# A windowed-attention and expert layer on one core: masks moved from TensorE to VectorE, norm roots from VectorE to ScalarE, shift rows placed by DMA

## The chip, the core and the metric

The kernel runs on one core of one Trainium2 chip. The metric is device time in microseconds (us), the median of the runs of one program. A profile is one profiled execution of the same program, taken by the hardware profiler.

The engines are called by their names in the profile: PE is TensorE (matmuls), PEld its weight loads, DVE is VectorE, ACT is ScalarE, POOL is GpSimd and SP is SyncE, which here only issues DMAs.

## The reference

The input x is 32 sequences of 256 tokens with 128 features. Two residual stages follow each other; the change touches the first one.

```python
x = x + layernorm(attention(layernorm(x)))          # stage 1: 16 heads of 8, causal, window of 128
x = x + layernorm(ffn(layernorm(x)))                # stage 2: 8 experts of capacity 160, overflow MLP

def attention(h):
    q, k, v = h @ Wq.T, h @ Wk.T, h @ Wv.T          # 16 heads of 8
    q, k = rotary(q), rotary(k)
    s = q @ k.T / sqrt(8)                           # 256 x 256 for each head
    s = where((j > i) | (j < i - 127), -inf, s)     # a row sees itself and the 127 before it
    return softmax(s) @ v @ Wo.T + bo

def layernorm(x):
    return (x - mean(x)) / sqrt(var(x) + 1e-5)
```

All data are float32.

## The kernel before

**Stages.** Stage 1 goes over the 32 sequences, one to a step; stage 2 (lines 1152 to 1531) is untouched by the change but for one table load. Each engine runs its own program in order, and semaphores join them. A step n of stage 1 works on several sequences at once: scores and softmax of sequence n, row maxima of n + 1, transposes of keys and queries of n + 2, projection and rotary of n + 3, the first norm of n + 4 and n + 5, output projection of n - 1, and the two norms after it of n - 2 and n - 3. The order is written out by hand in one `step` for each engine (SP L392, DVE L621, POOL L929, ACT L1100, PE L1411) and runs from n = -5 to 35; `steady` (L1534) puts n = 4 to 24 in a loop.

**Units.** A sequence has 256 queries in two halves and 16 heads in four groups g of four. A unit u = 3g + k, from 0 to 11, is one 128 x 512 score tile: k = 0 is the first query half of a group (four heads by 128 keys), k = 1 and 2 are the second half, two heads by 256 keys each. In PE's step, units follow each other: at place u stand the scores of unit u of sequence n, the maxima scores of unit u + 2 of sequence n + 1 (for u of 10 and 11 units 0 and 1 of n + 2), and then other matmuls.

**Row maxima.** `max_scores` (L1297) makes, for each unit, two matmuls into one of two PSUM banks `ps_a`: first the mask (the identity times `mask_sb`, bf16, L1311), then queries times keys on top of it (L1312). The keys stand in `k_diag`, block-diagonal over the heads, so that one matmul serves several heads. `row_max` (L453) on DVE takes the maximum over the keys, negated, into `neg_max` (L466). With two banks, `max_scores(u)` waits until `row_max(u - 2)` is through (L1303), and `row_max(u)` waits for `max_scores(u)`.

**The shift.** The negated maxima are added to the scores inside the score matmul: `aug` holds for each token and head 32 numbers (query or key in high and low parts, and in slots 24 and 25 the shift in two parts against ones on the key side). POOL's `shift` (L877) writes the negated maxima of a half (groups 0 and 1, or 2 and 3) into the slots of `aug`, PE's `q_T_shifted` (L1288) transposes the whole `aug` of that half again (four 128 x 128 transposes through `aug_T`, L1260), ACT's `evict_q` (L1059) copies 128 x 512 to `qT`, and SP's `spread_q` (L382) places it block-diagonally into `q_diag` with four DMAs, for which it waits until the scores of the sequence before no longer read that half. The same queries were transposed once before without a shift, for the maxima (`q_T`, L1279, evicted by `evict_q_max`, L1053). `spread_k` (L372) places the keys with four DMAs for each half. SP's order in a step is: queries half 1 of n, keys half 0 of n + 2, queries half 0 of n + 1, keys half 1 of n + 2.

**The bank `ps_w`.** Transposes of `aug`, the projection to q, k and v (`qkv`, L1247) and the transpose of the normed input all go through the two banks `ps_w`, so each waits until the one before is evicted; `qkv(n + 3, 1)` waits for `evict_q(n, 1)` (L1256).

**Norm roots.** DVE takes mean and variance of up to six 128-token tiles in a step (`norm_stats_of`, `norm_aggregate`) and then 1/sqrt(var + eps) in `rsqrt` (L82): an integer first guess in three instructions (L87, L90, L93) and three Newton rounds of three (L97, L100, L103), all on 128 x 6 numbers, one waiting for the other. Row maxima of units 7, 8 and 9 and `divide` (L468) stand between them. `norm_rsqrt` ends with the bias `ln_b` (L524), which releases ACT's `scale_x` and `scale_xn2`. After it come `row_max` 10, `norm_residual`, `row_max` 11, `add_residual`, `row_max` 0 of n + 2, `attn_out` and `row_max` 1.

Of the kernel before, what the change touches and what calls it, by code (L numbers as in the profile page):

```python
# [56 lines left out]
MAGIC = 1597463007.0  # L57
# [24 lines left out]
def rsqrt(nc, st, var, y, h, t, between=None):  # L82


    v = nc.vector
    other = between or (lambda k: None)
    st.did(v.tensor_scalar(h, var, EPS, None, ALU.add))  # L87
    other(0)
    st.wait()
    st.did(v.tensor_scalar(t.bitcast(I32), h.bitcast(I32), 1, None, ALU.arith_shift_right))  # L90
    other(1)
    st.wait()
    st.did(v.tensor_scalar(y.bitcast(I32), t.bitcast(I32), -1.0, MAGIC, ALU.mult, ALU.add))  # L93
    other(2)
    for k in range(3):
        st.wait()
        st.did(v.tensor_tensor(t, y, y, ALU.mult))  # L97
        other(3 * k + 3)
        st.wait()
        st.did(v.scalar_tensor_tensor(t, t, -0.5, h, ALU.mult, ALU.mult))  # L100
        other(3 * k + 4)
        st.wait()
        st.did(v.scalar_tensor_tensor(y, t, 1.5, y, ALU.add, ALU.mult))  # L103
        other(3 * k + 5)
    st.wait()


RSQRT_STEPS = 12
# [8 lines left out]
def settle(eng, passed):  # L117


    eng.sem_inc(passed, 1)  # L120
# [9 lines left out]
def layer_kernel(nc, x, w_qkvo, bo, cos, sin, masks, eye, router_w, router_b, w1, b1, w2, b2,  # L130
                 ow1, ob1, ow2, ob2, tri, rank_table, tokens, idx_init, out, slot_tok, x1_dram):
    ctx = ExitStack()
    with ctx:
# [58 lines left out]
        ln_t = sb("ln_t", [P, LNS], held=phase1)  # L192
        xnT = sb("xnT", [P, T], held=phase1)
# [72 lines left out]
        norms_step = sem("norms_step")  # L266
        stats_ready = sem("stats_ready")
# [16 lines left out]
        qt_shifted = sem("qt_shifted")  # L284
# [4 lines left out]
        qT_ready = sem("qT_ready")  # L289
# [53 lines left out]
        NORMS = 2 * LNS + RSQRT_STEPS + TT  # L343
# [13 lines left out]
        def _(sp):  # L357
# [24 lines left out]
            def spread_q(b, half):  # L382

                sp.wait_ge(qT_ready, 2 * b + half + 1)
                settle(sp, sp_passed)
                wait(sp, s_done, NU * (b - 1) + NU // 2 * (half + 1))
                for c in range(HG):
                    q = slice(32 * c, 32 * c + 32)
                    sp.dma_start(q_diag[q, 2 * half:2 * half + 2, c, :].bitcast(F32),
                                 qT[q, 2 * half:2 * half + 2].bitcast(F32)).then_inc(q_spread[half], 16)  # L390

            def step(n, par, has):  # L392
                if has(n):
                    spread_q(n, 1)
# [1215 lines left out]
```

## Time and profile before

| | us |
|---|---|
| median of 3 runs | 851.59 |
| lowest and highest run | 850.78, 852.34 |
| profiled execution, its own time | 848.64 |
| span of its instructions | 846.9 |
| PE busy | 757.2 (89% of the span) |
| DVE busy | 660.0 (78%) |
| ACT busy | 551.0 (65%) |
| POOL busy | 482.6 (57%) |

The span reaches from the first to the last instruction; the profiled execution's time has 1.7 us more around it. Busy time is the union of an engine's instruction spans, so pipelined instructions that overlap count once. Matmul ends are modelled, and some matmul records are missing from the trace.

### The profile page before, as it was taken

Reading aid. Unit: us, or ns where it says so; the run is one execution under the profiler, and the core shown is the slowest. Engines: PE = TensorE matmul, PEld = TensorE weight load, DVE = VectorE, ACT = ScalarE, POOL = GpSimd, SP = SyncE. Lnnn points to the kernel's source line nnn. Section 1 sums busy time; section 2 is a strip of 40 time slices with the busy share of each in tenths; the row PEclk is TensorE's granted clock in tenths of the full one; section 3 lists DMA queues with packets and bytes.
Section 4 is the critical chain, followed back from the end, with each engine's and each line's share of the span. In section 5 each row is a group of like instructions: output and inputs, shape, how many; then the busy total and the mean of one; then the engine's idle time right before and its main releaser. Section 6 shows DMA issues by size and latency. Waiting matters only on the chain.

```text
span 846.9 us, 20715 instructions
## 1 busy us (share of the span) xinstructions
PE 757.2 (89%) x5572; PEld 497.2 (59%) x5652; DVE 660.0 (78%) x2059; ACT 551.0 (65%) x1214; POOL 482.6 (57%) x820
## 2 busy tenths in 40 slices
PE   1689999999999999999999999999997679999790
PEld 0356656666666666666665666666654367777690
DVE  8688788888888888888888888888997456755651
ACT  1367777777777777777777777777766314444661
POOL 6255665666565566556665555665655577764033
PEclk9999999999999999999999999999999879999996
DMA  8222222222222222222222222222221198122120
GB/s 238 64 65 65 60 52 61 54 52 53 59 56 56 59 53 50 54 57 50 50 56 56 59 54 58 53 52 60 54 51 27 26 150 228 47 50 62 31 77 17
DMA packets 68496, 54.47 MB, mean 64 GB/s; under 512 B 12576, under 2 KB 63520, under 8 KB 68448
## 3 DMA queue, kind: packets, MB, share of 16 engines
q1 hardware_dynamic: 63456, 48.75, 25.1%
q10 hardware_dynamic: 1872, 3.80, 1.6%
q0 software_dynamic: 3120, 1.35, 0.9%
q8 instruction: 21, 0.34, 0.2%
q14 instruction: 27, 0.22, 0.1%
HBM read 11.24 MB, written 9.08 MB: 24 GB/s over the span
## 4 chain that ended last, share of the span: by engine, by line
PE 45%; DVE 33%; issue 14%; ACT 4%; DVEq 1%; POOL 1%; ACTq 0%; DMA 0%; SPq 0%; POOLq 0%
DVE neg_max L466 8%; PE ps_w L1257 7%; PE ps_s L1407 6%; PE ps_a L1312 5%; PE ps_s L1326 4%; PE ps_a L1311 4%; DVE ln_h L87 3%; PE ps_w L1397 3%; DVE ln_t L100 3%; PE ps_a L1397 3%; DVE ln_t L97 3%; PE ps_o L1336 3%; DVE ln_y L103 2%; DVE rope_c L446 2%; DVE ln_mv L510 2%
## 5 line engine op out<-in xcount | busy, mean ns | idle before, releaser
L466 DVE TENSOR_REDUCE neg_max<-ps_a 128x2 f32<-128x512 f32 (+1 forms) x384 | 262.2, 684 | 66.1 <-PE ps_a L1312 65.9
L1077 ACT ACTIVATE probs<-ps_s 128x512 f32<-128x512 f32 x384 | 235.1, 613 | 50.5 <-PE ps_s L1326 47.7
L1312 PE MATMUL ps_a<-k_diag,qT_max 128*128 128x512 f32 x384 | 225.3, 587 | 5.0 <-DVE neg_max L466 5.0
L903 POOL TENSOR_SCALAR_AFFINE_SELECT probs<-probs 128x512 f32<-128x512 f32 x256 | 156.9, 637 | 75.9 <-ACT probs L1077 75.8
L1326 PE MATMUL ps_s<-q_diag,kT 128*128 128x512 f32 x384 | 186.7, 488 | 0.5 <-ACT probs L1077 0.5
L913 POOL TENSOR_SCALAR_AFFINE_SELECT probs<-probs 128x512 f32<-128x512 f32 x128 | 81.7, 639 | 96.3 <-ACT probs L1077 92.0
L1311 PE MATMUL ps_a<-mask_sb,eye_b 128*128 128x512 bf16 x304 | 119.3, 392 | 18.7 <-DVE neg_max L466 12.6
L1264 PEld LDWEIGHTS ps_w<-eye_r,aug 128*128 128x128 f32 x768 | 84.3, 141 | 26.4 <-issue 9.6
L1311 PEld LDWEIGHTS ps_a<-mask_sb,eye_b 128*128 128x128 bf16 x384 | 36.9, 96 | 104.2 <-DVE neg_max L466 54.5
L1264 PE MATMUL ps_w<-eye_r,aug 128*128 128x128 f32 x768 | 93.1, 245 | 3.6 <-ACT v_raw L1032 2.5
L1326 PEld LDWEIGHTS ps_s<-q_diag,kT 128*128 128x128 f32 x384 | 72.2, 188 | 20.3 <-issue 13.1
L1336 PE MATMUL ps_o<-probs,v_aug 128*32 128x256 f32 x1024 | 81.8, 391 | 0.0
L1312 PEld LDWEIGHTS ps_a<-k_diag,qT_max 128*128 128x128 f32 x384 | 77.6, 202 | 0.7 <-issue 0.7
L918 POOL DMA_INDIRECT slot_tok<-tok_id,slot_i x64 | 63.7, 995 | 19.4 <-issue 19.1
L1056 ACT CAST qT_max<-ps_w 128x512 fp32r<-128x512 f32 x64 | 38.5, 602 | 54.2 <-PE ps_w L1264 54.2
L1407 PEld LDWEIGHTS ps_s<-ow_sb,hid 128*128 128x128 f32 x512 | 63.9, 204 | 6.2 <-issue 5.7
L1407 PE MATMUL ps_s<-ow_sb,hid 128*128 128x128 f32 x512 | 64.2, 288 | 0.0
L1257 PE MATMUL ps_w<-w_sb,xnT 128*128 128x384 f32 x128 | 61.1, 564 | 3.0 <-ACT xnT L1027 0.9
L1081 ACT COPY oT<-ps_o 128x256 f32<-128x256 f32 x128 | 48.2, 377 | 20.3 <-PE ps_o L1341 19.6
L1097 ACT ACTIVATE hid<-ps_w,ob_sb 128x512 f32<-128x512 f32 x32 | 21.6, 685 | 47.7 <-PE ps_w L1397 47.1
L1050 ACT CAST kT<-ps_w 128x512 fp32r<-128x512 f32 x64 | 37.4, 586 | 23.1 <-PE ps_w L1264 23.1
L1341 PE MATMUL ps_o<-probs,v_aug 128*32 128x128 f32 x1024 | 51.4, 273 | 0.0
(138 smaller groups left out, 1329.1 us busy)
## 6 DMA issues: line engine op xcount, KB each, us to landing
k_diag<-kT SPq DMA_DIRECT2D x256, 64.0 KB, 2.0
q_diag<-qT SPq DMA_DIRECT2D x256, 64.0 KB, 2.0
x_dram<-x_sb SPq DMA_DIRECT2D x1, 4096.0 KB
out_x<-fin SPq DMA_DIRECT2D x16, 256.0 KB
w_sb<-in_w SPq DMA_DIRECT2D x8, 256.0 KB, 5.2
slot_tok<-tok_id,slot_i POOLq DMA_INDIRECT x64
probs<-in_masks SPq DMA_DIRECT2D x1, 512.0 KB, 3.9
ow_sb<-in_ow SPq DMA_DIRECT2D x2, 256.0 KB, 3.3
```

The costliest lines, as they stand in the source:

```text
L466: v.tensor_reduce(o, i, AX.X, ALU.max, negate=True).then_inc(max_done, 1)
L903: last = gp.affine_select(out=d, in_=d, compare_op=ALU.is_ge, fill=zero, base=1 - a, pattern=[[0, HG], [3 - 2 * a, P]], channel_multiplier ...
L913: gp.affine_select(out=d, in_=d, compare_op=ALU.is_ge, fill=zero, base=0, pattern=[[0, HG], [1, P]], channel_multiplier=-1)
L918: gp.indirect_dma_start(out=slot_tok, out_offset=bass.IndirectOffsetOnAxis(ap=slot_i[:, t:t + 1], axis=0), in_=tok_id[:, t:t + 1], in_offs ...
L1077: s.activation(o, i, ACT.Exp, scale=SM_SCALE).then_inc(exp_done, 1)
L1257: mm(ps_w[:, t, 0:3 * D], xnT[:, t * P:(t + 1) * P], w_sb[:, 0:3 * D])\
L1264: last = tr(w_flat[:, g * T + t * P:g * T + t * P + P].bitcast(F32R), aug[par][:, t, first + HG * g:first + HG * g + HG, :] .rearrange("p ...
L1311: mm(bank, eye_b[:], mask_sb[:, min(k, 1), :], start=True, stop=False)
L1312: mm(bank, q, keys, start=False, stop=True).then_inc(sa_done, 1)
L1326: mm(ps_s[u % 2][:], keys, q).then_inc(s_done, 1)
L1336: mm(ps_o[q, 0:T], v_aug[par][:, 0, HG * g + c, :], probs[g % 2][:, c, 1:3].rearrange("p a q -> p (a q)"), start=True, stop=False, tile_po ...
L1407: last = mm(y_bank[par][:, c * D:(c + 1) * D], hid[par][:, m, c * P:(c + 1) * P], ow2_sb[:, m, :], start=(m == 0), stop=(m == HC - 1))
```

## The change

On PE, the mask matmul and its accumulation stay only for k = 0 units (4 of 12). For k = 1 and 2 the score tile has no mask in it; DVE's `row_max` makes two `tensor_tensor_reduce` of 128 x 256 in place of one reduction of 128 x 512: each adds the bf16 mask, negates, writes the result back to the PSUM bank and gives the minimum as one number for each row.

The norm root starts on ACT: Ln of variance + eps, then Exp of -0.5 times it, in the step's places 6 and 7. DVE makes one Newton round of three instructions after `row_max` 9 (the first before, the others behind `row_max` 10). ACT loads one table set that holds Ln and Exp ahead of stage 1, and one with Sqrt ahead of stage 2.

The negated maxima no longer go into `aug`. POOL writes them to a small `neg_parts` (128 x 16 for each half and token tile), PE transposes those alone (two transposes for each half instead of four), ACT copies 16 x 256 to `negT`, and SP places them with two more DMAs of 8 KB into partitions 24 and 25 of `q_diag`. The queries themselves go to `q_diag` (24 rows of each 32) from the one transpose made for the maxima, with the same four DMAs. `aug` is one buffer instead of three, `qT` is three instead of two single ones. POOL no longer clears the shift slots in each step.

```diff
-def rsqrt(nc, st, var, y, h, t, between=None):
...
-RSQRT_STEPS = 12
+NEWTON = 3
...
-        aug = [sb(f"aug{i}", [P, TT, 2 * NH, SLOT], F32R, held=phase1) for i in range(RING)]
+        aug = sb("aug", [P, TT, 2 * NH, SLOT], F32R, held=phase1)
...
-        qT_max = sb("qT_max", [P, G, T], F32R, held=phase1)
-        qT = sb("qT", [P, G, T], F32R, held=phase1)
+        qT = [sb(f"qT{i}", [P, G, T], F32R, held=phase1) for i in range(RING)]
+        neg_parts = sb("neg_parts", [P, 2, TT, 2, NH // 2], F32R, held=phase1)
+        negT = sb("negT", [NH, 2, T], F32R, held=phase1)
...
-            def spread_q(b, half):
-
-                sp.wait_ge(qT_ready, 2 * b + half + 1)
+            def spread_q(b, i, half):
+
+                sp.wait_ge(qtmax_ready, 2 * b + half + 1)
                 settle(sp, sp_passed)
                 wait(sp, s_done, NU * (b - 1) + NU // 2 * (half + 1))
                 for c in range(HG):
-                    q = slice(32 * c, 32 * c + 32)
+                    q = slice(32 * c, 32 * c + 24)
                     sp.dma_start(q_diag[q, 2 * half:2 * half + 2, c, :].bitcast(F32),
-                                 qT[q, 2 * half:2 * half + 2].bitcast(F32)).then_inc(q_spread[half], 16)
+                                 qT[i][q, 2 * half:2 * half + 2].bitcast(F32)).then_inc(q_spread[half], 16)
+
+            def shift_rows(b, half):
+
+                sp.wait_ge(negT_ready, 2 * b + half + 1)
+                settle(sp, sp_passed)
+                wait(sp, s_done, NU * (b - 1) + NU // 2 * (half + 1))
+                for a in range(2):
+                    sp.dma_start(q_diag[24 + a:25 + a, 2 * half:2 * half + 2, :, :].bitcast(F32),
+                                 negT[NH // 2 * a:NH // 2 * (a + 1), half, :].bitcast(F32))\
+                        .then_inc(shift_in[half], 16)
 
             def step(n, par, has):
                 if has(n):
-                    spread_q(n, 1)
+                    spread_q(n, par, 1)
+                    shift_rows(n, 1)
                 if has(n + 2):
                     spread_k(n + 2, (par + 2) % RING, 0)
                 if has(n + 1):
-                    spread_q(n + 1, 0)
+                    spread_q(n + 1, (par + 1) % RING, 0)
+                    shift_rows(n + 1, 0)
                 if has(n + 2):
                     spread_k(n + 2, (par + 2) % RING, 1)
...
                 if k == 0:
-                    o = neg_max[:, 0, HG * g:HG * g + HG]
-                    i = ps_a[u % 2][:].rearrange("p (h k) -> p h k", h=HG)
-                else:
-                    o = neg_max[:, 1, HG * g + 2 * (k - 1):HG * g + 2 * k]
-                    i = ps_a[u % 2][:].rearrange("p (h k) -> p h k", h=2)
-                v.tensor_reduce(o, i, AX.X, ALU.max, negate=True).then_inc(max_done, 1)
+                    v.tensor_reduce(neg_max[:, 0, HG * g:HG * g + HG],
+                                    ps_a[u % 2][:].rearrange("p (h k) -> p h k", h=HG),
+                                    AX.X, ALU.max, negate=True).then_inc(max_done, 1)
+                    return
+                settle(dve, dve_passed)
+                for c in range(2):
+                    i = ps_a[u % 2][:, c * T:(c + 1) * T]
+                    h = HG * g + 2 * (k - 1) + c
+                    last = v.tensor_tensor_reduce(i, i, mask_sb[:, 1, 0:T], -1.0, -NEG, ALU.add, ALU.min,
+                                                  neg_max[:, 1, h:h + 1])
+                last.then_inc(max_done, 1)
...
+            def norm_newton(n, has, st, parts, k):
...
+                    dve.wait_ge(ln_root, 2 * n + 12)
...
+                    st.did(v.scalar_tensor_tensor(ln_t[:, cs], ln_h[:, cs], -0.5, ln_h[:, cs],
+                                                  ALU.mult, ALU.mult))
...
+                    st.did(v.scalar_tensor_tensor(ln_t[:, cs], ln_mv[:, cs, 1], EPS, ln_t[:, cs],
+                                                  ALU.add, ALU.mult))
...
+                    st.did(v.scalar_tensor_tensor(ln_y[:, cs], ln_t[:, cs], 1.5, ln_h[:, cs],
+                                                  ALU.add, ALU.mult))
...
+                for k in range(3):
+                    if has(n + 1):
+                        row_max(n + 1, 7 + k)
...
+                    if has(n - 1) and k == 1:
                         divide(n - 1, 1)
                 if parts:
-                    norm_rsqrt(n, has, st, parts, between)
...
+                    norm_newton(n, has, st, parts, 0)
                 if has(n + 1):
                     row_max(n + 1, 10)
...
+                if parts:
+                    norm_newton(n, has, st, parts, 1)
+                    norm_newton(n, has, st, parts, 2)
+                    norm_newton(n, has, st, parts, 3)
...
-                gp.memset(a[:, :, 0:NH, 24:26].bitcast(F32), 0.0).then_inc(aug_ready, 1)
...
-                st.did(gp.tensor_copy(aug[par][:, :, h, 24], neg_max[:, :, h]))
+                st.did(gp.tensor_copy(neg_parts[:, half, :, 0], neg_max[:, :, h]))
...
-            def evict_q(b, half):
-
-                act.wait_ge(qt_shifted, 2 * b + half + 1)
-                wait(act, q_spread[half], 16 * HG * b)
-                s.copy(qT[:, 2 * half:2 * half + 2, :],
-                       ps_w[:, half].rearrange("p (g t) -> p g t", t=T)).then_inc(qT_ready, 1)
+            def evict_neg(b, half):
+
+                act.wait_ge(neg_psum, 2 * b + half + 1)
+                wait(act, shift_in[half], 32 * b)
+                s.copy(negT[:, half, :], ps_w[0:NH, half, 0:T]).then_inc(negT_ready, 1)
...
+            def norm_log(n, cs):
+
+                act.wait_ge(norms_step, (n + 5) * NORMS + 2 * LNS)
+                s.activation(ln_log[:, cs], ln_mv[:, cs, 1], ACT.Ln, bias=eps_sb[:, 0:1])\
+                    .then_inc(ln_root, 1)
+
+            def norm_root(n, cs):
+
+                act.wait_ge(ln_root, 2 * n + 11)
+                s.activation(ln_h[:, cs], ln_log[:, cs], ACT.Exp, scale=-0.5).then_inc(ln_root, 1)
...
                     if has(n):
                         exps(n, u)
+                    if cs and u == 6:
+                        norm_log(n, cs)
+                    if cs and u == 7:
+                        norm_root(n, cs)
...
+            act.preload_act_table_set("natural_log_exp_and_others")
             steady(act, step)
...
+            act.preload_act_table_set("sqrt_and_others")
...
-            def q_T_shifted(b, par, half):
+            def neg_T(b, half):
+
                 pe.wait_ge(shift_step, 4 * b + 2 * half + 2)
...
-                aug_T(par, 0, half).then_inc(qt_shifted, 1)
+                for t in range(TT):
+                    last = tr(ps_w[0:NH, half, t * P:(t + 1) * P].bitcast(F32R),
+                              neg_parts[:, half, t].rearrange("p a h -> p (a h)"), eye_r[:])
+                last.then_inc(neg_psum, 1)
...
-                mm(bank, eye_b[:], mask_sb[:, min(k, 1), :], start=True, stop=False)
-                mm(bank, q, keys, start=False, stop=True).then_inc(sa_done, 1)
+                if k == 0:
+                    mm(bank, eye_b[:], mask_sb[:, 0, :], start=True, stop=False)
+                mm(bank, q, keys, start=k > 0, stop=True).then_inc(sa_done, 1)
...
                 if u in (0, 6):
                     pe.wait_ge(q_spread[u // 6], 16 * HG * (b + 1))
+                    pe.wait_ge(shift_in[u // 6], 32 * (b + 1))
```

## Rows read from the trace of the kernel before

**Rows 1.** Busy tenths of two engines in 40 equal slices of the span.

```profile
PE   1689999999999999999999999999997679999790
...
DVE  8688788888888888888888888888997456755651
```

**Rows 2.** Timeline of VectorE: the rotary product (L446) of sequences 3 and 31.

```profile
55.23 0.68 DVE L446 TENSOR_TENSOR rope_c<-ps_w,cos_sb 128x512 f32<-128x512 f32 x1
...
592.48 0.68 DVE L446 TENSOR_TENSOR rope_c<-ps_w,cos_sb 128x512 f32<-128x512 f32 x1
```

**Rows 3.** One period in two stretches: length, busy us of each engine (instructions), clock, DMA.

```profile
302.31:312.35 10.04, 9.38 (x84) 6.07 (x77) 9.54 (x30) 6.63 (x14) 7.16 (x13) 1.00 0.22 52
312.35:321.80 9.45, 9.34 (x72) 5.85 (x73) 7.22 (x22) 8.18 (x21) 4.44 (x9) 1.00 0.24 56
```

**Rows 4.** Chain of waits in that period, pieces on TensorE: start, us, what.

```profile
313.01 0.29 PE ps_w L1264 x4
...
313.60 0.27 PE ps_a L1311
...
320.69 0.23 PE ps_a L1311
```

**Rows 5.** Timeline of VectorE from the first stretch on: start, us, instruction.

```profile
302.31 0.68 DVE L446 TENSOR_TENSOR rope_c<-ps_w,cos_sb 128x512 f32<-128x512 f32 x1
302.90 0.42 DVE L447 TENSOR_TENSOR rope_s<-ps_w,sin_sb 128x256 f32<-128x256 f32 x1
303.23 0.42 DVE L449 TENSOR_TENSOR rope_s<-ps_w,sin_sb 128x256 f32<-128x256 f32 x1
...
305.36 0.50 DVE L510 BATCH_NORM_AGGREGATE ln_mv<-ln_st 128x2 f32<-128x6 f32 x6
306.04 0.61 DVE L87 TENSOR_SCALAR ln_h<-ln_mv 128x6 f32<-128x6 f32 x1 [0.18 <-DVE ln_mv L510]
...
307.14 0.68 DVE L466 TENSOR_REDUCE neg_max<-ps_a 128x2 f32<-128x512 f32 x1
307.75 0.15 DVE L93 TENSOR_SCALAR ln_y<-ln_t 128x6 int32<-128x6 int32 x1
...
309.03 0.69 DVE L466 TENSOR_REDUCE neg_max<-ps_a 128x2 f32<-128x512 f32 x1
...
310.13 0.15 DVE L97 TENSOR_TENSOR ln_t<-ln_y 128x6 f32<-128x6 f32 x1
...
311.64 0.69 DVE L466 TENSOR_REDUCE neg_max<-ps_a 128x4 f32<-128x512 f32 x1
...
312.64 0.17 DVE L524 SCALAR_TENSOR_TENSOR ln_b<-ln_mv,ln_y 128x6 f32<-128x6 f32 x1
```

**Rows 6.** Groups by line and shape: count | busy us, mean ns | idle before.

```profile
L100 DVE SCALAR_TENSOR_TENSOR ln_t<-ln_t,ln_h 128x6 f32<-128x6 f32 x72 | 20.9, 291 | 1.6
...
L1156 ACT ACTIVATE y_h<-y_mv,eps_sb 128x4 f32<-128x4 f32 x16 | 4.7, 293 | 15.4 <-DVE y_mv L721 15.4
```

**Rows 7.** Start and end of stage 1: VectorE's root twice, and ScalarE's table load.

```profile
6.06 4.01 DVE L87 TENSOR_SCALAR ln_h<-ln_mv 128x2 f32<-128x2 f32 x1
...
9.34 1.28 ACT L1010 ACT_TABLE_LOAD   x1 [0.94 <-issue]
...
648.18 0.17 DVE L87 TENSOR_SCALAR ln_h<-ln_mv 128x4 f32<-128x4 f32 x1
...
653.13 0.61 DVE L524 SCALAR_TENSOR_TENSOR ln_b<-ln_mv,ln_y 128x4 f32<-128x4 f32 x1
```

**Rows 8.** SP's queue around the period's middle, one landing, and the scores that wait.

```profile
31.43 2.04 DMA k_diag<-kT
...
306.69 2.51 SPq L379 DMA_DIRECT2D k_diag<-kT  x4
309.79 2.50 SPq L389 DMA_DIRECT2D q_diag<-qT  x4
...
316.64 0.69 PE L1326 MATMUL ps_s<-q_diag,kT 128*128 128x512 f32 x1
```

More of the change, by code:

```diff
@@ L56 @@
 EPS = 1e-5
-MAGIC = 1597463007.0
 LAST = 2 * N
@@ L79, in wait @@
             settle(self.eng, plain)
-def rsqrt(nc, st, var, y, h, t, between=None):
[L85 to L105, printed above, removed]
-RSQRT_STEPS = 12
+NEWTON = 3
 EARLY = 29
@@ L283, in layer_kernel @@
         qt_done = sem("qt_done")
-        qt_shifted = sem("qt_shifted")
+        neg_psum = sem("neg_psum")
+        shift_in = [sem(f"shift_in{i}") for i in range(2)]
         qtmax_ready = sem("qtmax_ready")
@@ L663, in step @@
                     norm_aggregate(st, parts)
[L665 to L668 removed]
+                for k in range(3):
+                    if has(n + 1):
+                        row_max(n + 1, 7 + k)
                         if mark:
[L670 removed]
+                            route_mark(0, 3 + k)
                         if place:
[L672 to L673 removed]
+                            route_slot(0, 4 + k)
+                    if has(n - 1) and k == 1:
                         divide(n - 1, 1)
                 if parts:
[L677 to L680 removed]
+                    norm_newton(n, has, st, parts, 0)
                 if has(n + 1):
@@ L873, in low_parts, with shift @@
                 gp.tensor_tensor(a[:, :, NH:, 8:16], rope[:, :, NH:],
-                                 a[:, :, NH:, 0:8].bitcast(F32), ALU.subtract)
-                gp.memset(a[:, :, 0:NH, 24:26].bitcast(F32), 0.0).then_inc(aug_ready, 1)
-            def shift(b, par, half):
+                                 a[:, :, NH:, 0:8].bitcast(F32), ALU.subtract).then_inc(aug_ready, 1)
+            def shift(b, half):
                 pool.wait_ge(max_done, NU * b + NU // 2 * (half + 1))
+                wait(pool, neg_psum, 2 * b + half - 1)
                 settle(pool, pool_passed)
@@ L940, in step @@
                 if has(n + 1):
-                    shift(n + 1, (par + 1) % RING, 0)
+                    shift(n + 1, 0)
                 if has(n + 3):
@@ L1033, in evict_v, with high_parts @@
                     .then_inc(vraw_ready, 1)
-            def high_parts(b, par, part):
-                a = aug[par]
+            def high_parts(b, part):
+                a = aug
                 if part == 0:
-                    if isinstance(b, int) and b < RING:
-                        act.wait_ge(ones_ready, b + 1)
+                    if isinstance(b, int) and b == 0:
+                        act.wait_ge(ones_ready, 1)
+                    wait(act, qt_done, 2 * b)
                     act.wait_ge(rope_ready, b + 1)
@@ L1098, in hidden_relu, with norm_cols @@
                                  bias=ob1_sb[:, m:m + 1]).then_inc(hid_ready, 1)
+            def norm_cols(n, has):
+                q = [q for q, b in ((0, n + 5), (1, n - 2), (2, n - 3)) if has(b)]
+                return slice(q[0] * TT, q[-1] * TT + TT) if q else None
+            def norm_log(n, cs):
[5 more added lines that the diff above has]
+                s.activation(ln_h[:, cs], ln_log[:, cs], ACT.Exp, scale=-0.5).then_inc(ln_root, 1)
             def step(n, par, has):
                 i2 = (par + 2) % RING
+                cs = norm_cols(n, has)
                 for u in range(NU):
@@ L1255, in qkv, with aug_T @@
                 else:
-                    pe.wait_ge(qT_ready, 2 * b - 4)
+                    pe.wait_ge(negT_ready, 2 * b - 4)
                 mm(ps_w[:, t, 0:3 * D], xnT[:, t * P:(t + 1) * P], w_sb[:, 0:3 * D])\
                     .then_inc(qkv_done, 1)
-            def aug_T(par, first, half):
+            def aug_T(first, half):
                 for g in (2 * half, 2 * half + 1):
```

114 lines of the change are left out of this document (57 added, 57 removed).

## The prediction

> **What bounds the kernel now.** I began with the busy shares in slices: PE stands at 9 of 10 from slice 3 to slice 30 and DVE at 8, then both fall [rows 1]. So stage 1, three quarters of the time, is what can move, and two engines are near full in it at once. The second view is the start of one instruction that comes once a sequence: the rotary product of sequence 3 starts at 55.23 and that of sequence 31 at 592.48 [rows 2], so a period is 537.25 / 28 = 19.19 us. Third, I split one period of 19.49 us where the chain of waits changes engine [rows 3]. In the first stretch (10.04 us) DVE is busy 9.54 and PE 9.38: the chain runs through DVE's rotary, divide, aggregates, root and row maxima 5 to 9. In the second (9.45 us) PE is busy 9.34 and DVE 7.22: the chain runs through PE, with one step over ACT's eviction of the shifted queries. The reader is to see that PE is busy for 18.72 of 19.49 us over both and DVE for 16.76: relief on DVE alone would gain some 0.8 us before PE closes the gap, and relief on PE alone would leave the first stretch at DVE's length. The change relieves both; what decides is how much of it DVE's masked maximum takes back.
>
> **PE, step by step.** Eight of twelve mask matmuls go. One holds the chain for 0.23 to 0.27 us [rows 4]; I take 0.23, as the weight load of the score matmul, until now covered by the mask matmul, must hide behind the matmul before it. That is 8 x 0.23 = 1.84. The second transposes take 0.29 for four [rows 4]; two remain in each half, which saves 2 x 0.145 = 0.29. Four masks and one half fall in each stretch, so PE needs 9.38 - 0.92 - 0.15 = 8.31 in the first and 9.34 - 0.92 - 0.15 = 8.27 in the second, 16.6 together.
>
> **DVE, the root.** The instructions from the first guess to the third round fill the gaps between row maxima 7, 8 and 9: 306.04 to 307.14, 307.75 to 309.03 and 310.13 to 311.64 [rows 5], which is 1.10 + 1.28 + 1.51 = 3.89 us, all in the first stretch. In their place come three Newton instructions, and the bias stays; they stand behind row maximum 9, so they fall in the second stretch, where 0.4 us of the old root stood (from 312.35 until the next maximum, just behind the bias at 312.64 [rows 5]). Their nearest row means 0.29 us each [rows 6], so 4 x 0.29 - 0.4 = 0.8 us more (between 0.2 us each and the 0.61 of the slow ones, as at 306.04 [rows 5]: 0.4 to 2.0). Ln and Exp on ACT, some 0.3 us each [rows 6], come after the exponentials of places 6 and 7 while DVE is at maxima 8 and 9, and ACT gives back two evictions of 128 x 512 for 16 x 256; it is busy 14.81 of 19.49 us [rows 3], and stays at about that. They cost nothing as long as ACT reaches place 7 before DVE ends maximum 9; without that cover they would cost 0.6 us a step.
>
> **DVE, the masked maximum.** This is the unknown. Now one reduction of 512 elements takes 0.61 start to start (307.14 to 307.75 [rows 5]). Afterwards a unit is two two-input passes of 256 from PSUM, each with one number a row as a second result. The same pass without that result is the rotary's half, 0.33 start to start (302.90 to 303.23 [rows 5]), so below 2 x 0.33 = 0.66 a pair can hardly go. Above, passes and small results that don't overlap at all would cost 2 x (0.42 + 0.15) [rows 5] and 0.05 for the semaphore step in front, 1.19. I price the second result like the small aggregates, six in 0.50 us or 0.07 apart [rows 5], which gives 2 x (0.33 + 0.07) + 0.05 = 0.85, and take P = 0.90, since TensorE waits for the last result's end. That is nearer the lower end, as the rotary half has the new pass's very shape and source. Eight units a step pay 0.29 each, 2.3 us: three in the first stretch (5, 7, 8), five in the second (10, 11, 1, 2, 4).
>
> The plain reduction (0.61) costs no more than a plain pass over as many elements (302.31 to 302.90, 0.59 [rows 5]); by that a second result would be free, P 0.71 and DVE 1.5 us shorter. Against it stands the Trainium skill (VectorE: DVE Perf Modes, section Two Vector instructions with no wait between them): an operation that also writes out its accumulator is two instructions, the main one and an accumulator read. By that rule 0.71 is out of reach, and the period would be some 0.5 us longer than by the row; no row here shows such a read.
>
> **The sum.** DVE needs 10.04 - 3.89 + 3 x 0.29 = 7.0 in the first stretch and 7.22 + 0.8 + 5 x 0.29 = 9.5 in the second, 16.5 together; PE needs 8.3 and 8.3. With two banks an engine can run at most two units ahead, so the period lies between the larger total, 16.6, and the sum of the larger part of each stretch, 8.3 + 9.5 = 17.8. I take 17.4, nearer the latter, as two units are little beside five. That is 1.8 us off 19.19, over 28 periods 50 us. Ahead of the first period DVE's first guess waits 4.01 us at 6.06 [rows 7] behind clearing work on POOL; then the root needs ACT, whose first table load ends at 10.62 [rows 7], so the first norm ends about 2 us sooner, and the third one's root, on the chain there too, shrinks by 3, of which I count 2: together 4 us. In the last steps a root with little beside it takes from 648.18 to the bias at 653.13, about 5 us [rows 7], and some 1.8 after the change (2 x 0.3 on ACT, 4 x 0.29 on DVE); with two steps of full maxima that is 6 us. In all 60 us. The profiled execution took 848.64 us (its span 846.9 and 1.7 around it), so 788.6; the median of the runs, 851.59, stands 0.35% higher, and on it I predict 791. Edits of no cost: POOL's slot clearing (POOL is busy 11.6 of 19.49 [rows 3]), the smaller buffers, and stage 2, which moves forward whole.
>
> **SP's queue.** A step now issues 16 DMAs, four in 2.50 us [rows 8], and then 20, or 12.5 us of 17.4. Queued behind the wait for the shift rows are the next keys. The tight run is keys, queries and then the two new rows: from 306.69 ten issues of 0.625 us and a landing of 2.04 [rows 8] end at 314.4. The scores that need them start at 316.64 [rows 8]; with 0.92 + 0.15 off PE, and its idle 0.66 of the first stretch gone, at 314.9. So 0.5 us cover is left of 2.9, and I cost the rows at nothing.
>
> **Rivals.**
> 1. *VectorE becomes the bound.* P lies at 1.0 to 1.19, since each pass must drain before its result can be read. At 1.19, DVE needs 6.15 + 3 x 0.58 and 8.02 + 5 x 0.58, 18.8 us: 0.4 off the period, 11 us, and with the 10 of the ends 831. For it speaks that no row has such a result; against it that DVE's instructions overlap by some 0.08 us wherever nothing waits [rows 5].
> 2. *The shift rows land late.* A landing of 8 KB into one partition takes 3 us and not 2.04, so the scores of unit 0 wait 0.5 us in each step and PE with them: 14 us, 805. For it: the cover above is thin. Against it: these DMAs are small, and PE has slack in the second stretch.
> 3. *More than forecast.* P is 0.66 to 0.71 and Newton meets no delay, so PE alone bounds at 16.6: 2.6 x 28 + 10 = 83 us, 768.
> 4. *Slower.* Each pass reads and writes the same PSUM bank; if the two share its port, elements go at half rate, and 256 cost what 512 do now, 0.59 [rows 5]. Then P is 2 x (0.59 + 0.07) + 0.05 = 1.37 and DVE needs 14.2 + 8 x 0.76 = 20.3 us: 1.1 us more a period, 30 us less 10, so 872. It decides from P = 1.28 on, where DVE's total passes 19.55. No row writes a tile back to PSUM from DVE, which is why it stays open; every PSUM read here goes at one rate.
> 5. *Nothing gained.* If Ln and Exp called each other's tables out, two loads of 1.28 us [rows 7] a step would push ACT from 15 to 17.5 us, with the exponentials waiting behind them; with P high as well the time would be as before. The Trainium skill (ScalarE: Activation LUTs, section Table sets: the hidden batching unit) names one set that holds both. By that rule the loads don't come; the trace of before has no Ln to show it.
>
> **How the numbers follow.** Forecast 0.55, its own range 778 to 803 (period 17.0 to 17.8); VectorE as bound 0.18 (805 to 831); late rows 0.10; more than forecast 0.09; slower 0.06; nothing 0.02. The range from 768 to 832 takes in both ends of P; it leaves out the slower case and the far tails of the others, some 0.15. Faster by over 0.2% is the sum of the first four, 0.92, same 0.02, slower 0.06. About 0.2% is what a measurement can tell here: the three runs span 850.78 to 852.34.
>
> **What would show it.** Right: the rotary product's starts lie 17.4 us apart; a masked unit takes 0.85 to 0.95 us start to start; PE's idle time is still a few per cent; the wait of scores for the DMA into `q_diag` is near nothing; one table load in stage 1. Wrong: a masked unit above 1.0 us with PE's mask-free matmul waiting for it (rival 1, above 1.28 rival 4); scores waiting for the shift rows (rival 2); a period below 17 with DVE idle before the maxima (rival 3). The forecast falls if PE's share drops well below 0.9 in the middle slices.

## The result and the profile after

The median falls from 851.24 us (850.78 to 852.34) to 823.32 (821.59 to 824.77), a ratio of 0.9669 with a 95% interval of 0.9645 to 0.9694: 28 us faster, where 60 were forecast. The profiled execution took 824.31 us, its span is 822.5.

The page's busy shares and tenths, and of its groups the masked maximum, its accumulator read and the score matmul (count | busy us, mean ns | idle before, releaser):

```profile
PE 712.4 (87%) x5268; PEld 461.6 (56%) x5268; DVE 589.1 (72%) x2467; ACT 534.1 (65%) x1294; POOL 478.0 (58%) x784
...
PE   2578999999999999999999999999887699999790
...
DVE  4367788778878887788878887888895354756651
...
L459 DVE CUSTOM_DVE_ANT_0 ps_a<-ps_a,mask_sb 128x256 f32<-128x256 f32 x512 | 208.0, 448 | 106.7 <-PE ps_a L1350 94.8
...
L1365 PE MATMUL ps_s<-q_diag,kT 128*128 128x512 f32 x384 | 182.3, 476 | 24.3 <-DMA q_diag<-negT 16.5
...
L459 DVE DVE_READ_ACCUMULATOR2_ANT neg_max<- 128x1 f32 x512 | 72.7, 142 | 0.0
```

Against [rows 1], DVE has left 8 for 7 and 8, and waits 94.8 us for maxima scores: it no longer bounds the first stretch, though the chain of waits still passes through it for some 3 us of the period (314.76 to 317.76). The new entry is 16.5 us in which PE's scores wait for the DMA that places the shift rows. The rotary product of sequences 3, 16 and 31:

```profile
60.35 0.69 DVE L435 TENSOR_TENSOR rope_c<-ps_w,cos_sb 128x512 f32<-128x512 f32 x1
...
297.30 0.69 DVE L435 TENSOR_TENSOR rope_c<-ps_w,cos_sb 128x512 f32<-128x512 f32 x1
...
571.35 0.69 DVE L435 TENSOR_TENSOR rope_c<-ps_w,cos_sb 128x512 f32<-128x512 f32 x1
```

Against [rows 2] the period is 511.0 / 28 = 18.25 us and not 19.19, which is 26.3 us less; sequence 3 starts 5.1 later, and what follows the last product takes 251.15 (822.5 - 571.35) and not 254.42 (846.9 - 592.48), 3.3 less. The sum is the 24.4 us between the spans.

VectorE in the period, start, us, instruction: a masked unit's two halves with their reads, then the first of the Newton round and, last, the bias.

```profile
301.26 0.43 DVE L459 CUSTOM_DVE_ANT_0 ps_a<-ps_a,mask_sb 128x256 f32<-128x256 f32 x1 [0.27 <-DVE ln_mv L505]
301.61 0.14 DVE L459 DVE_READ_ACCUMULATOR2_ANT neg_max<- 128x1 f32 x1
301.61 0.47 DVE L459 CUSTOM_DVE_ANT_0 ps_a<-ps_a,mask_sb 128x256 f32<-128x256 f32 x1
301.99 0.14 DVE L459 DVE_READ_ACCUMULATOR2_ANT neg_max<- 128x1 f32 x1
...
304.34 0.16 DVE L521 SCALAR_TENSOR_TENSOR ln_t<-ln_h 128x6 f32<-128x6 f32 x1
...
306.13 0.17 DVE L533 SCALAR_TENSOR_TENSOR ln_b<-ln_mv,ln_y 128x6 f32<-128x6 f32 x1
```

A masked unit takes 0.35 + 0.38 = 0.73 us start to start (301.26 to 301.61 to 301.99). Now ScalarE: the root's Ln and Exp, the first eviction of the shift rows, and the only table loads:

```profile
8.95 1.28 ACT L1181 ACT_TABLE_LOAD   x1 [0.94 <-issue]
...
302.62 0.29 ACT L1118 ACTIVATE ln_log<-ln_mv,eps_sb 128x6 f32<-128x6 f32 x1
...
303.76 0.22 ACT L1124 ACTIVATE ln_h<-ln_log 128x6 f32<-128x6 f32 x1
303.86 0.34 ACT L1074 CAST negT<-ps_w 16x256 fp32r<-16x256 f32 x1
...
658.65 1.28 ACT L1204 ACT_TABLE_LOAD   x1
```

The shift rows lie ready at 303.86 + 0.34 = 304.20. SP's queue in the same period:

```profile
301.67 2.62 SPq L356 DMA_DIRECT2D k_diag<-kT  x4
304.57 3.34 SPq L366 DMA_DIRECT2D q_diag<-qT  x4
308.04 1.39 SPq L375 DMA_DIRECT2D q_diag<-negT  x2
309.70 2.64 SPq L356 DMA_DIRECT2D k_diag<-kT  x4
```

They are issued at 308.04, 3.8 us after they are ready, for SP is issuing keys and queries without a gap of over 0.3 us. The chain of waits (start, us, what) goes that way:

```profile
307.82 0.25 PE ps_s L1365
308.07 0.65 SPq L375
308.71 0.04 issue
308.76 1.96 DMA q_diag<-negT
310.72 0.12 issue
310.84 0.51 PE ps_s L1365
```

### The profile page after: what moved, and what is told of

The parts are those of the page before. It is cut to its first block, busy times and chain, and to the rows that moved or that the text cites. A ratio compares the mean times of both kernels' runs of the same rounds, so it can differ in the third digit from the quotient of the medians.

```text
span 822.5 us, 20972 instructions
## 1 busy us (share of the span) xinstructions
PE 712.4 (87%) x5268; PEld 461.6 (56%) x5268; DVE 589.1 (72%) x2467; ACT 534.1 (65%) x1294; POOL 478.0 (58%) x784
## 4 chain that ended last, share of the span: by engine, by line
PE 64%; DVE 9%; DMA 9%; issue 7%; ACT 5%; SPq 4%; POOL 1%; ACTq 0%; DVEq 0%; POOLq 0%
PE ps_s L1365 11%; PE ps_a L1350 8%; PE ps_s L1446 6%; DMA q_diag<-negT 6%; PE ps_o L1375 6%; PE ps_w L1297 5%; PE ps_w L1290 4%; PE ps_b L1392 4%; PE ps_w L1436 4%; PE ps_a L1436 3%; DVE ps_a L459 3%; PE ps_a L1349 2%; PE ps_o L1380 2%; DMA x_sb<-in_x 2%; PE ps_b L1429 2%
## 5 line engine op out<-in xcount | busy, mean ns | idle before, releaser
L459 DVE CUSTOM_DVE_ANT_0 ps_a<-ps_a,mask_sb 128x256 f32<-128x256 f32 x512 | 208.0, 448 | 106.7 <-PE ps_a L1350 94.8
L1365 PE MATMUL ps_s<-q_diag,kT 128*128 128x512 f32 x384 | 182.3, 476 | 24.3 <-DMA q_diag<-negT 16.5
L1350 PE MATMUL ps_a<-k_diag,qT 128*128 128x512 f32 x384 | 184.7, 482 | 4.1 <-DVE neg_max L459 3.2
L451 DVE TENSOR_REDUCE neg_max<-ps_a 128x4 f32<-128x512 f32 x128 | 87.2, 682 | 5.7 <-PE ps_a L1350 5.5
L1350 PEld LDWEIGHTS ps_a<-k_diag,qT 128*128 128x128 f32 x384 | 76.0, 198 | 20.6 <-DVE neg_max L459 18.5
L459 DVE DVE_READ_ACCUMULATOR2_ANT neg_max<- 128x1 f32 x512 | 72.7, 142 | 0.0
L1297 PE MATMUL ps_w<-eye_r,aug 128*128 128x128 f32 x512 | 64.3, 250 | 5.1 <-ACT v_raw L1041 4.9
L1297 PEld LDWEIGHTS ps_w<-eye_r,aug 128*128 128x128 f32 x512 | 55.8, 142 | 21.4 <-issue 12.3
L1067 ACT CAST qT<-ps_w 128x512 fp32r<-128x512 f32 x64 | 38.6, 603 | 29.8 <-PE ps_w L1297 22.8
L1349 PE MATMUL ps_a<-mask_sb,eye_b 128*128 128x512 bf16 x128 | 51.1, 399 | 6.3 <-DMA k_diag<-kT 4.2
```

What stands on the lines that cost most here:

```text
L451: v.tensor_reduce(neg_max[:, 0, HG * g:HG * g + HG], ps_a[u % 2][:].rearrange("p (h k) -> p h k", h=HG), AX.X, ALU.max, negate=True).then_ ...
L459: last = v.tensor_tensor_reduce(i, i, mask_sb[:, 1, 0:T], -1.0, -NEG, ALU.add, ALU.min, neg_max[:, 1, h:h + 1])
L1297: last = tr(w_flat[:, g * T + t * P:g * T + t * P + P].bitcast(F32R), aug[:, t, first + HG * g:first + HG * g + HG, :] .rearrange("p h s - ...
L1350: mm(bank, q, keys, start=k > 0, stop=True).then_inc(sa_done, 1)
L1365: mm(ps_s[u % 2][:], keys, q).then_inc(s_done, 1)
```

## The experiments

The theory from these rows: SP's issue queue makes the rows late, and with that undone the mask and root parts give what was forecast. The rivals: the rows' landing, or VectorE's pairs, or PE alone. The first four ran beside a kernel before of 852.2 us, the second four of 850.09, the last four of 850.56. In the first group one run of the kernel before took 1422.75 us; it is left out of the 852.2.

**e1_one_dma.** Both shift rows in one DMA.

```diff
-                for a in range(2):
-                    sp.dma_start(q_diag[24 + a:25 + a, 2 * half:2 * half + 2, :, :].bitcast(F32),
-                                 negT[NH // 2 * a:NH // 2 * (a + 1), half, :].bitcast(F32))\
-                        .then_inc(shift_in[half], 16)
+                sp.dma_start(q_diag[24:26, 2 * half:2 * half + 2, :, :].rearrange("p g c t -> p (g c) t").bitcast(F32),
+                             negT[:, half, :].bitcast(F32)).then_inc(shift_in[half], 16)
```

> One DMA of 16 rows to two partitions places both shift rows of a half, in place of two DMAs; all else as changed. Theory A (SP's queue runs through without a gap from the keys of half 0 over the queries to the shift rows, and the scores of unit 0 wait for the last landing): one issue of 0.7 us less ahead of that landing, so the wait of 0.58 us on TensorE goes and the period falls from 18.25 to about 17.65 us: 806 us, plus or minus 4. Theory B (VectorE's masked maxima set the period): no change, 823. Theory C (the rows land slowly because they go into one partition): the landing stays and so does most of the wait, 815 to 823.

Measured: 802.25 us (ratio 0.9405, 0.9381 to 0.9430), period 17.65: theory A. One issue of 0.66 us in each half, in place of two in 1.39, gives back 21 us of the 32 missing.

**e2_no_rows** and **e3_no_rows_32.** No row DMA at all; in e3 the query copies take 32 rows again.

```diff
-                    shift_rows(n, 1)
-                    shift_rows(n + 1, 0)
-                    pe.wait_ge(shift_in[u // 6], 32 * (b + 1))
```

```diff
-                    q = slice(32 * c, 32 * c + 24)
+                    q = slice(32 * c, 32 * c + 32)
```

> Leaves out the DMAs that place the shift rows and the waits for them, so the exponentials are taken without the shift; the maxima, their transposes and evictions stay. Theory A: SP issues 16 DMAs a step, the wait of the scores is gone, and what is left is TensorE with ScalarE's evictions: a period of 17.4 to 17.6 us and 4 us less at the start, 798 to 804 us. Theory B: no change in the period, 823. Theory C: as A.

> As the kernel without the shift rows, but the queries are copied in 32 rows of each 32 and not in 24 (the other eight hold zeros). The four issues of 24 rows take 3.35 us in the trace after the change and four of 32 rows 2.5 us before it. Theory A1 (the issue costs more for 24 rows than for 32): four issues take 2.5 us again, the time is as without the rows or up to 3 us less. Theory A2 (they are longer because of what else runs then): they stay at 3.35 us.

Measured: 792.99 us (0.9308, 0.9279 to 0.9338) at a period of 17.43, and 793.17 (0.9298, 0.9266 to 0.9331) at 17.48. This is the floor that timely rows can reach. The period of e2 is as expected; its time is 5 us under the expected range, as the end is shorter, too: 248.01 us behind the last rotary product (791.2 - 543.19) against 251.15. SP's four query issues in e2, then in e3:

```profile
304.65 3.33 SPq L366 DMA_DIRECT2D q_diag<-qT  x4
```

```profile
304.73 2.50 SPq L366 DMA_DIRECT2D q_diag<-qT  x4
```

Taking 24 rows of each 32 costs SP 0.83 us an issue (3.33 / 4), taking all 32 costs 0.62 as in [rows 8]. Without rows to be late it changes no time.

**e4_undo_mask.** The whole change with the mask matmuls back on PE and the plain reduction on VectorE (the lines of the diff for `row_max` and `max_scores` undone).

```diff
-                if k == 0:
-                    mm(bank, eye_b[:], mask_sb[:, 0, :], start=True, stop=False)
-                mm(bank, q, keys, start=k > 0, stop=True).then_inc(sa_done, 1)
+                mm(bank, eye_b[:], mask_sb[:, min(k, 1), :], start=True, stop=False)
+                mm(bank, q, keys, start=False, stop=True).then_inc(sa_done, 1)
```

> The masks of all units go back to TensorE, and VectorE reduces 512 elements again; root and shift rows stay as changed. By the terms of the sum: TensorE needs 8 x 0.23 = 1.84 us more a period on 16.95 busy, so 18.8, VectorE 8 x 0.15 less. If late rows are the only loss, the longer TensorE run hides them: period 18.8 to 19.1, 838 to 846 us. If the masks cost TensorE nothing because their matmul hides a weight load, the time stays at 823.

Measured: 817.03 us (0.9589, 0.9555 to 0.9623), period 18.17. This missed what I expected: with its mask part undone the change is faster by 6 us, though PE has eight matmuls a step more; 4.2 of them lie ahead of sequence 3 (56.11 against 60.35), 2.4 in the period. From 100 to 500 us PE is busy for 396.78 of 400 us, and its scores hardly wait for the rows (total, times, longest; after the change 13.8 us in 20 waits):

```profile
PE ps_s L1359 <- DMA q_diag<-negT: 1.6, 3, 0.7
```

So in e4 PE's longer work covers the rows. In the whole change the time that the masks leave free on PE goes into waiting for them.

**e5_split_one.** All of e1's edit, and two of the four query copies issued ahead of the keys' copies.

```diff
+                if has(n + 1):
+                    spread_q(n + 1, (par + 1) % RING, 0, range(2))
                 if has(n + 2):
                     spread_k(n + 2, (par + 2) % RING, 0)
                 if has(n + 1):
-                    spread_q(n + 1, (par + 1) % RING, 0)
+                    spread_q(n + 1, (par + 1) % RING, 0, range(2, HG))
                     shift_rows(n + 1, 0)
```

> Shift rows in one transfer as in e1, and SP's issues for the next batch's first query half split around those of the keys' first half (two copies ahead of them, two behind), so that SP is less likely to be busy when the shift rows are evicted. Theory A (what is left of the rows' lateness in e1 is SP's issue queue): the period falls from e1's 17.65 us to the 17.43 to 17.50 us that e2 and e3 had with no rows at all, time 793 to 798 us. Theory B (in e1 the rows are already in time and the rest of the period is set elsewhere): no change, 800 to 804 us. Theory C (the keys' copies, issued later by 1.7 us, become what the maxima wait for): slower than e1, over 806 us.

Measured: 793.55 us (0.9339, 0.9320 to 0.9359), period 17.47: theory A, the floor of e2.

**e6_root_back.** e1 with the old twelve-step root on VectorE.

```diff
-                    norm_newton(n, has, st, parts, 0)
+                    norm_rsqrt(n, has, st, parts, between)
...
-                        norm_log(n, cs)
-                        norm_root(n, cs)
```

> e1 with the twelve-step root of the kernel before back on VectorE in place of Ln, Exp and the Newton round (same mathematical result). Theory A (as forecast, the steps of the root lie on the path that sets the period, in its first stretch): 3.9 us of VectorE come back there and 0.8 leave the second stretch; between 1.2 and 3.1 us a period, times 28: 836 to 889 us, centre 845. Theory B (with PE busy 96% in e1, VectorE has slack enough to take the root beside PE): under 0.3 us a period, 802 to 810 us.

Measured: 858.64 us (1.0092, 1.0063 to 1.0121), period 19.45. Theory A: 56 us slower than e1, and slower than the kernel before. The page's chain by engine now begins with VectorE:

```profile
DVE 36%; PE 36%; issue 17%; ACT 3%; DMA 3%; DVEq 2%; POOL 1%; SPq 1%; ACTq 0%; POOLq 0%
```

**e7_old_shift.** The kernel before with the mask and root parts (their lines of the diff), without the shift part.

```diff
-                v.tensor_reduce(o, i, AX.X, ALU.max, negate=True).then_inc(max_done, 1)
+                    last = v.tensor_tensor_reduce(i, i, mask_sb[:, 1, 0:T], -1.0, -NEG, ALU.add, ALU.min,
+                                                  neg_max[:, 1, h:h + 1])
...
-                    norm_rsqrt(n, has, st, parts, between)
+                    norm_newton(n, has, st, parts, 0)
```

> The kernel before with the mask part and the root part of the change, and without the shift part: query transposes carry the shift, all q rows are issued after it. It tells what the first two parts bring without the new row path. Theory A (the row path costs the change 0.8 us a period, and a path with four copies after the shift, 2.5 us of issue and 2.04 of landing, is late by as much as the one with two row issues, 1.4 and 1.96, behind a busy queue): period 18.0 to 18.5 us, 815 to 830 us, near the whole change's 823. Theory B (the old path has cover enough, and only PE's work counts, 0.29 us more than in e2's 17.43): period 17.7, 800 to 806 us. Theory C (mask and root bring nothing without the shift part): over 840 us.

Measured: 802.10 us (0.9430, 0.9407 to 0.9452), period 17.77. Theory B: two of the three parts bring 48 us alone, and the third takes 20 of them away.

**e8_mask_on_pe.** e1 with e4's edit; its half on VectorE:

```diff
-                    last = v.tensor_tensor_reduce(i, i, mask_sb[:, 1, 0:T], -1.0, -NEG, ALU.add, ALU.min,
-                                                  neg_max[:, 1, h:h + 1])
+                v.tensor_reduce(o, i, AX.X, ALU.max, negate=True).then_inc(max_done, 1)
```

> e1 with the mask matmuls back on PE for the second half's maxima, and VectorE's plain reduction. Theory A (once the rows are in time, the mask part is worth its PE time; with it undone PE alone bounds the period at the 18.0 to 18.17 us of e4): 811 to 818 us, 10 to 15 us slower than e1, and hardly faster than e4's 817, in which PE was busy 99%. Theory B (the mask part brings nothing, and e4 was faster than the whole change because VectorE's pairs cost more than the matmuls): equal to or under e1, 795 to 803 us.

Measured: 807.84 us (0.9530, 0.9485 to 0.9576), period 17.89. The sign is theory A's, the size is about half of it: the mask part is worth 5.6 us in e1, or 7.6 with each set against the kernel before beside it.

**e9_split_two.** The whole change, two row issues and all, with e5's order on SP and nothing else.

```diff
+                    spread_q(n + 1, (par + 1) % RING, 0, range(2))
...
                     spread_k(n + 2, (par + 2) % RING, 0)
...
-                    spread_q(n + 1, (par + 1) % RING, 0)
+                    spread_q(n + 1, (par + 1) % RING, 0, range(2, HG))
```

> The whole change with its two row issues, and only the order on SP changed: two of the four query copies go ahead of the keys' copies, as in e5. Theory A (what makes the rows late is what stands ahead of them in SP's queue, not their own two issues or their landing): about 1.65 us of issue time leave the stretch between the keys and the rows, period 17.5 to 17.75 us instead of 18.25, time 794 to 806 us. Theory B (two issues of 0.70 us and a landing of 1.96 are what is late, whatever stands ahead): at most 0.1 us a period, 819 to 824 us.

Measured: 793.99 us (0.9331, 0.9314 to 0.9348), period 17.46. Theory A, at the lower edge of its range. The rotary product of sequences 3, 17 and 31, SP's queue around the second, the first scores that need its last rows, and PE's waits from 100 to 500 us (total, times, longest):

```profile
55.75 0.68 DVE L437 TENSOR_TENSOR rope_c<-ps_w,cos_sb 128x512 f32<-128x512 f32 x1
...
299.21 0.68 DVE L437 TENSOR_TENSOR rope_c<-ps_w,cos_sb 128x512 f32<-128x512 f32 x1
...
544.67 0.69 DVE L437 TENSOR_TENSOR rope_c<-ps_w,cos_sb 128x512 f32<-128x512 f32 x1
```

```profile
301.38 1.80 SPq L366 DMA_DIRECT2D q_diag<-qT  x2
303.58 2.59 SPq L356 DMA_DIRECT2D k_diag<-kT  x4
306.28 1.69 SPq L366 DMA_DIRECT2D q_diag<-qT  x2
308.09 1.39 SPq L375 DMA_DIRECT2D q_diag<-negT  x2
```

```profile
311.73 0.69 PE L1367 MATMUL ps_s<-q_diag,kT 128*128 128x512 f32 x1
```

```profile
PE ps_w L1292 <- ACT negT L1076: 6.2, 23, 0.4
PE ps_w L1292 <- ACT xnT L1038: 5.9, 21, 0.3
PE ps_a L1352 <- DVE neg_max L461: 2.4, 6, 0.6
...
```

And the longest of the whole change, in the same stretch:

```profile
PE ps_s L1365 <- DMA q_diag<-negT: 13.8, 20, 1.2
```

Counted from the rotary product, the keys are issued at 4.37 in both kernels (301.67 - 297.30, 303.58 - 299.21), and the rows at 10.74 after the change (308.04 - 297.30) and at 8.88 in e9: 1.86 us sooner, and the wait of the scores is gone from the list.

**e10_root_alone** and **e11_shift_alone.** The kernel before with one part of the change each, the first by these lines and those on ScalarE, the second by the whole of the shift path.

```diff
-                    norm_rsqrt(n, has, st, parts, between)
+                    norm_newton(n, has, st, parts, 0)
```

```diff
-                    spread_q(n + 1, 0)
+                    spread_q(n + 1, (par + 1) % RING, 0)
+                    shift_rows(n + 1, 0)
```

> The kernel before with the root part alone. Theory A (the root was what bound the first stretch, and with it gone PE bounds all of the period, masks and the full shifted transposes included): e8's 17.89 us plus the 0.29 us of transposes, about 18.2 us a period, 810 to 818 us. Theory B (root and mask part only pay together, since the maxima behind the mask matmuls stay late): over 830 us.

> The kernel before with the shift part alone, its two row issues on SP in the order of the whole change. Theory A (in a period of 19.2 us that VectorE and PE set, the rows have cover, and 0.29 us of PE are worth half or nothing): 842 to 853 us. Theory B (the rows are late here too, since SP's copies follow the same evictions): 0.5 to 0.8 us a period more than that, 860 to 875 us.

Measured: 816.46 us (0.9578, 0.9546 to 0.9609), period 18.26; and 843.21 (0.9913, 0.9893 to 0.9933), period 18.92. Both theory A: the root alone brings 34 us, and at a period near 19 the rows, in the whole change's own SP order, are in time: from 100 to 500 us PE waits 11.5 us for VectorE's maxima there, and for no rows.

**e12_xn2_later.** All of e5's edits, and ScalarE's scaling of the second norm's tile one place later in its step.

```diff
-                    if has(n - 3) and u == 10:
+                    if has(n - 3) and u == 11:
                         scale_xn2(n - 3)
```

> e5, and ScalarE's scaling of the second norm's tile (two instructions, 0.91 us) moved from ahead of the eviction of the first norm's transposes to behind the exponentials that follow it. Theory A (in e5 the 0.28 us for which PE waits for that eviction are on the path): period 17.2 us, 784 to 790 us. Theory B (another wait takes their place at once, as PE is busy for 96% of the time): 790 to 796 us. Theory C (the second norm's tile becomes late for its transposes): over 797 us.

Measured: 786.58 us (0.9237, 0.9212 to 0.9262), the fastest here, period 17.23 by the products of sequences 3 and 31:

```profile
55.04 0.69 DVE L435 TENSOR_TENSOR rope_c<-ps_w,cos_sb 128x512 f32<-128x512 f32 x1
...
537.42 0.69 DVE L435 TENSOR_TENSOR rope_c<-ps_w,cos_sb 128x512 f32<-128x512 f32 x1
```

Theory A: the period falls by 0.24 us, nearly all of the 0.28 for which PE had waited for `xnT`.

The chain of waits of the whole change named the row issues. In three ways, without touching the mask or root part, e1 took back most of what they cost, and e5 and e9 all of it (17.47 and 17.46 against e2's 17.43). What the parts bring, against the kernel before of the same call:

| parts | us |
|---|---|
| root (e10) | -34.1 |
| shift (e11) | -7.4 |
| root and mask (e7) | -48.0 |
| mask and shift, rows in one DMA (e6) | +8.6 |
| root and shift (e4), rows in one DMA (e8) | -35.2, -42.3 |
| all three | -27.9 |
| all three, rows in one DMA (e1) | -49.9 |
| all three, rows in time (e9) | -56.6 |

## Why the prediction missed half of the gain

**The step that failed is SP's queue.** The run of ten issues and a landing ahead of the scores was priced at 7.67 us and took 9.05, so the rows, costed at nothing, came late.
- Its sum. Nine issues of 0.625 us and the landing of 2.04 from 306.69 on end at 314.36. A landing in the chain counts from the start of the last issue, as after the change: it begins at 308.76, when the second of the two row issues (308.04 to 309.43) starts. So the 314.4 stands as a sum, and the cover of 0.5 us with it.
- Its prices. It took all ten issues at the rate of [rows 8]. The queries became copies of 24 rows, 3.34 us for four and not 2.50, which is the largest part. Between the groups SP stood still for 0.28 and 0.13 us, where the sum had nothing. The keys took 2.62, and the first row issue 0.72 until the second began. With the landing of 1.96, near its price, that makes 9.05 us from the keys' issue (301.67 to 310.72): 1.38 more than priced, the cover and 0.9 besides.
- The other side of the cover was right. Counted from the rotary product, the scores of unit 0 were to start at 12.59 (314.9 - 302.31). In e9, where nothing holds them for rows, they start at 12.52 (311.73 - 299.21), and after the change at 13.54 (310.84 - 297.30).
- What hangs on it. Rows ready at 304.20 lay behind query copies that could have gone earlier, as e9 shows. So in the whole change the order on SP, and not an engine's work, sets the period. That e4 with 18.17 and the whole change with 18.25 come out nearly alike is no common cause: PE's work bounds the one, late rows the other.

The price: against e9 it is 0.79 us a period (22.1 us), 4.6 at the start (60.35 - 55.75) and 4.3 at the end (251.15 against 791.5 - 544.67 = 246.83), 31 in all. **Rival 2** had the place and the wait (scores of unit 0 waiting some 0.5 us; 20 waits here are 13.8 us, 0.69 each) and gave 805; but it blamed a landing of 3 us, and that didn't come.

**With the rows in time the sum nearly holds, partly by luck.** Forecast: 50 us from the period, 4 from the start, 6 from the end. e9: 48.3, -0.5 and 7.6. The period came to 17.46 for 17.4, but not because VectorE's 9.5 us of the second stretch stand out. VectorE's term was too big: P is 0.73 us and not 0.90, as the result is read beside the next pass, and VectorE is busy for 14.7 us a period in e9 (336.89 / 400 x 17.46) where the sum had 16.5. It waits in e9, too, 65.6 us over the run for maxima scores. Most of what lies above PE's work there (17.46 against 16.72) is two short waits for ScalarE's evictions, 6.2 and 5.9 us in 400, 0.27 and 0.26 a period, which the prediction had not; e12 took one away. The start was wrong as well, and not by the rows alone. In e9 the rotary product of sequence 0 starts at 16.93 and not 19.47, sooner as forecast. But the next statistics on VectorE then wait until 24.46 for a load of x, which is now on the chain (start, us, what):

```profile
7.78 16.66 DMA x_sb<-in_x
```

So sequence 1 starts at 24.86 against 26.05, 1.2 us sooner; with the root alone (e10), without a row path, sequence 3 starts at 54.30 against 55.23, 0.9 sooner and not 4. In the rest of the fill the chain of the whole change runs through SP's issues, of which these are the last:

```profile
47.41 0.60 SPq L356
48.12 0.93 SPq L366
...
51.67 0.68 SPq L375
52.40 1.95 DMA q_diag<-negT
54.48 0.77 PE ps_s L1365
```

In e9 two of the query issues are gone from that chain and it still goes over SP, and the rest of the 1.2 us is lost.

**PE.** The three windows from 100 to 500 us (length, busy PE, PEld, DVE, ACT, POOL, clock, DMA) of e10, e7 and e9, in this order:

```profile
100.00:500.00 400.00, 398.29 (x3258) 260.44 (x3257) 309.62 (x872) 324.38 (x762) 252.73 (x480) 1.00 0.25 57
```

```profile
100.00:500.00 400.00, 383.05 (x3114) 251.13 (x3158) 343.30 (x1427) 326.77 (x781) 262.27 (x491) 1.00 0.26 60
```

```profile
100.00:500.00 400.00, 382.96 (x3123) 241.53 (x3126) 336.89 (x1457) 320.41 (x794) 265.89 (x477) 1.00 0.24 55
```

Per period that is PE 18.19 (398.29 / 400 x 18.26), 17.02 and 16.72 us. The total, 16.6, was nearly right and the transposes' 0.29 is 0.30; but the eight masks are worth 1.17, 0.15 each and not 0.23, so before the change the sum would be 16.72 + 1.17 + 0.30 = 18.19, and the starting 18.72 was high as well. The kernel before, whose matmuls are those of e10, is busy for 18.6 us a period by the same view (387.60 / 400 x 19.19): busy time on PE is not work alone. Why a mask held the chain for 0.23 us and is worth 0.15 was not tested.

**The root.** Its 3.89 us on the path were the right term and the largest: e6 loses 56 us by them, 1.8 us a period. In the period Ln and Exp cost nothing visible, as forecast: Exp ended at 303.98 and the first Newton instruction started at 304.34, right behind maximum 9. The stage has one table load, so rival 5 fell; by the Trainium skill's rule (ScalarE: Activation LUTs, section Table sets: the hidden batching unit) one set serves both, and the trace agrees with its single load at 8.95. **Rivals 1 and 4** fell with P = 0.73, **rival 3** was near on P (it had 0.66 to 0.71) and wrong about the time even with the rows in time: 794 in e9 and 787 in e12, where it had 768.

The rule weighed against the row holds in its first half: by the Trainium skill (VectorE: DVE Perf Modes, section Two Vector instructions with no wait between them) the pass and the accumulator read are two instructions, and the trace shows 512 reads of 142 ns. But the read starts together with the next pass (both at 301.61), so a pass costs 0.02 to 0.05 us over the rotary half's 0.33 [rows 5], near the row's 0.71 a pair.

Open: whether the remaining 0.5 us between PE's 16.72 and e12's 17.23 can go; no run tried it. PE's waits from 100 to 500 us in e12 are 6.1 us for ScalarE's eviction of the shift rows and 5.0 for VectorE's maxima.

## What to carry to other kernels

A queue that only issues has a critical path like an engine: sum every issue of a period by its own shape, with the gaps between them, and count from the wait at the head of the queue, since what lies ready behind it waits for all of it. When a change splits one transfer into an early bulk and a late small part, put the bulk ahead of the other traffic, and the late part next to its wait; here moving two issues was worth 29 us and no computation changed. And price a part alone and with the others: the masks cost 16 us with the old root (e6 against e11, though e6 also places the rows in one DMA) and bring 14 with the new one (e7 against e10).

## What the runs showed of the hardware

- An issue's length on SP goes by shape, and not by bytes alone: 64 KB from 32 rows 0.62 us, 48 KB from 24 rows 0.83, 8 KB into one row 0.70, 16 KB into two rows 0.66. The Trainium skill (DMA: Bandwidth & Descriptors, section Issuing engines are not separate DMA queues) calls the time to initiate a DMA usually small beside the DMA itself. Here one issue is a third and more of a landing of 1.96 us, which includes it, and ten in a row took 7.35 us (2.62 + 3.34 + 1.39), so the measurement decides otherwise.
- A two-input pass of 256 with a minimum beside it costs VectorE 0.35 to 0.38 us start to start with its read, against 0.33 without; writing the pass back to its own PSUM bank cost nothing that shows.
